# Folding a router's matrix into a low-rank layer's second weights, ternary weights by a sign on ScalarE, and fewer loads at the start

## The edit

The router's matrix (times the norm's weights) is multiplied on the chip, once, with the second layer's full weights (`fold_second`) and with all second low-rank factors (`fold_table`, stored to a small table in DRAM, `t_d`, from which each round loads its rows behind `second_load`). The down product and `finish` then carry eight more columns, which are the logits before the norm; `turn_c`, `router`, `turned` and `logit_out` are gone. GpSimd scales the logits of three rounds, VectorE those of the last. Two matrix pairs (the last two of nine) get their first compare as a sign on ScalarE (`w_sign`) and the second on VectorE after routing, among the first expert tiles (`w_signed`), and the load of `xs` waits for the first of them. On the host the common low-rank factors are laid beside the experts', so that the first loads are fewer; the first row's are issued by SyncE, the second row's by ScalarE. The first round uses three PSUM banks in turn for its hidden blocks instead of two at its start. The last round's `c_chain` stands behind some constants on GpSimd, and its `c_quant` behind the routing on VectorE.

The diff, cut to its core:

```diff
--- before.py
+++ after.py
...
-CC = 10
-W2C = 3 * R + D
+CC = 11
+DG = D + E
+W2C = 3 * R + DG
...
-        first = experts_of(0)
-        a_load(first)
-        for half in range(2):
-            b_load(first, half)
-        sp.dma_start(w2_raw[:, :, 0:R], a["ca2"]).then_inc(q.w2_in, 16)
-        sp.dma_start(w2_raw[:, :, R:], a["w2T"]).then_inc(q.w2_in, 16)
+        sp.sem_inc(q.sync_held, 1)
+        one = sp.value_load(a["ids"][0:1, 0:1], min_val=0, max_val=E - 1)
+        a_load(sp, one, 0)
+        b_load(sp, one, 0)
+        sp.sem_inc(q.sync_held, 1)
+        first = (one, sp.value_load(a["ids"][0:1, 1:2], min_val=0, max_val=E - 1))
+        sp.dma_start(w2_raw[:, :, :], a["w2c"]).then_inc(q.w2_in, 16)
+        second_load(first)
+        w_load(0, 0)
+        sp.wait_ge(q.tab_ok, 2)
+        sp.dma_start(t_d[0:E].rearrange("e r c -> (e r) c"), tab[:, 0, :]).then_inc(q.t_out, 16)
+        sp.dma_start(t_d[E:E + 1].rearrange("e r c -> (e r) c"), tab[0:R, 1, :]).then_inc(q.t_out, 16)
+        w_load(1, 1)
+        sp.wait_ge(q.t_out, 32)
         for k in range(3):
             for b in range(2):
-                sp.dma_start(b2_raw[k * R2 + R:(k + 1) * R2, b, :], a["cb2"]).then_inc(q.cb_in, 16)
-        second_load(first)
-        w_load(0, 0)
-        w_load(1, 1)
+                sp.dma_start(b2_raw[k * R2 + R:(k + 1) * R2, b, D:DG], t_d[E:E + 1].rearrange("e r c -> (e r) c")).then_inc(q.t2_in, 16)
+        table_load(first)
         sp.dma_start(bias_b[:, :], a["bias"].partition_broadcast(P)).then_inc(q.bias_in, 16)
-        sp.dma_start(gw[:, :, :], a["gate_wT"]).then_inc(q.gw_in, 16)
-        sp.dma_start(gnorm[:, :], a["gnorm"]).then_inc(q.gw_in, 16)
...
-        sp.wait_ge(q.w_out, WC * E)
-        sp.dma_start(xs[:, :, :], a["x"].rearrange("(t p) d -> p t d", p=P)).then_inc(q.xs_in, 16)
...
         for m in range(3):
             s_load(m, 0)
             s_load(m, 1)
+            if m == 0:
+                sp.wait_ge(q.w_out, WC * E)
+                sp.dma_start(xs[:, :, :], a["x"].rearrange("(t p) d -> p t d", p=P)).then_inc(q.xs_in, 16)
         for g in range(NF, NE):
...
+        def fold_table():
+            pe.wait_ge(q.gwok, 2)
+            pe.wait_ge(q.b2t_in, 16)
+            for k in range(KD):
+                mm(bank[FB][:, 0:E], b2t_raw[:, k, 0:E, :].rearrange("p e r -> p (e r)"), gw[:, k, :], start=k == 0, stop=k == KD - 1)
+            for k in range(KD):
+                last = mm(bank[FB][0:R, E:2 * E], b2t_raw[:, k, E, :], gw[:, k, :], start=k == 0, stop=k == KD - 1)
+            last.then_inc(q.fold, 1)
+        def fold_second(f):
+            if f == 0:
+                pe.wait_ge(q.wo_in, 16)
+            for k in range(KD):
+                last = mm(bank[FW][:, f * E:(f + 1) * E], wo_raw[:, k, f * P:(f + 1) * P], gw[:, k, :], start=k == 0, stop=k == KD - 1)
+            if f == KF - 1:
+                last.then_inc(q.fold, 1)
...
             first = isinstance(p, int) and p == 0
+            banks = UB0 if first else UB
             for f in range(KF):
-                if f in (2, 3):
+                if first:
+                    need(pe, q.hl, f - 2)
+                elif f in (2, 3):
                     pe.wait_ge(q.hl, KF * p + f - 1)
...
+                    up_main(1, banks)
                     low_rank(0)
+                    up_main(2, banks)
+                    fold_table()
                 if f == 0:
...
-                    up_main(f)
+                if not first or f > 2:
+                    up_main(f, banks)
...
+                if first and 3 <= f < 7:
+                    fold_second(2 * f - 6)
+                    fold_second(2 * f - 5)
...
-                    if 2 <= f < 2 + TP:
-                        turn_c(p - 1, f - 2)
-                    if 3 <= f < 3 + TP:
-                        router(p - 1, f - 3)
...
         with pe.Fori(1, NP - 1) as p:
             feed(p, True, True)
         feed(NP - 1, True, False)
         finish(NP - 1, 2)
         turn_low(NP - 1, 3)
+        w_sum(E - 1, 1)
         finish(NP - 1, 3)
-        w_sum(E - 1, 1)
-        for j in range(TP + 1):
-            if j < TP:
-                turn_c(NP - 1, j)
-            if j:
-                router(NP - 1, j - 1)
-        pe.wait_ge(q.lg_sb, NT)
-        w_sum(E, 0)
...
         sel = sel_b[:, :, :].rearrange("p t e -> p (t e)")
         mm(bank[RB][:, 0:NT * E], triu[:, :], sel, start=True, stop=True)
         mm(bank[RB][:, NT * E:2 * NT * E], ones[:, :], sel, start=True, stop=True).then_inc(q.r_inv, 1)
...
+        act.sem_inc(q.act_held, 1)
+        other = act.value_load(a["ids"][0:1, 1:2], min_val=0, max_val=E - 1)
+        a_load(act, other, 1)
+        b_load(act, other, 1)
...
+        act.dma_start(wo_raw[:, :, :], a["wo1"]).then_inc(q.wo_in, 16)
...
+        act.wait_ge(q.fold, 1)
+        cp(tab[:, 0, :], bank[FB][:, 0:E]).then_inc(q.tab_ok, 1)
+        cp(tab[0:R, 1, :], bank[FB][0:R, E:2 * E]).then_inc(q.tab_ok, 1)
...
+        def w_sign(n, c, odd):
+            if c == 0:
+                act.wait_ge(q.w_half, n - E + 2)
+            fn(w_dst(n)[:, c * F:(c + 1) * F], w_raws[odd][:, c * F:(c + 1) * F], ACT.Sign,
+               scale=-1.0, bias=level_of(n)[:, 4 + c // KD:5 + c // KD]).then_inc(q.w_sgn, 1)
...
-        for j in range(TP):
-            turned(NP - 1, j)
-            if j < WC:
-                w_abs(E, j, 0, NP + 1)
+        act.wait_ge(q.r_sub, 1)
+        fn(rt[1][:, :, :], rt[0][:, :, :], ACT.Exp).then_inc(q.r_exp, 1)
+        for c in range(WC):
+            w_abs(E, c, 0, NP + 1)
         for j in range(TP):
             c_round(NP - 1, j)
-        act.wait_ge(q.r_sub, 1)
-        fn(rt[1][:, :, :], rt[0][:, :, :], ACT.Exp).then_inc(q.r_exp, 1)
+        for c in range(WC):
+            w_sign(E - 1, c, 1)
...
         cp(a_re[:, :, :].rearrange("p k d -> p (k d)"), bank[0][:, :]).then_inc(q.m1e, 1)
         cp(a_im[:, :, :].rearrange("p k d -> p (k d)"), bank[1][:, :]).then_inc(q.m1e, 1)
+        for c in range(WC):
+            w_sign(E, c, 0)
...
+        def w_signed(n, c, odd):
+            cs = slice(c * F, (c + 1) * F)
+            k = c // KD
+            v.wait_ge(q.w_thr, 2 * (n + 1))
+            v.wait_ge(q.w_sgn, WC * (n - E + 1) + c + 1)
+            stt(w_dst(n)[:, cs], w_raws[odd][:, cs], level_of(n)[:, 2 + k:3 + k], w_dst(n)[:, cs], ALU.is_lt, ALU.min).then_inc(q.w_out, 1)
...
-        v.wait_ge(q.c_in, 16 * 6)
         b_split(0)
+        b_split_other()
         low_low(0)
...
-                if prev and 3 <= f < 3 + TP:
-                    logit_out(p - 1, f - 3)
                 if prev and 3 <= f < 3 + WC:
                     w_clip(2 * p - 1, f - 3, 1)
+            if isinstance(p, int) and p == 0:
+                v.wait_ge(q.w2g_h, 1)
+                tt(w2_lo[:, :, GC], bank[FW][:, 0:KF * E].rearrange("p (k c) -> p k c", k=KF), w2_hi[:, :, GC].bitcast(F32), ALU.subtract).then_inc(q.w2g_l, 1)
...
-        c_max(NP - 1, 3)
         w_level(E - 1)
-        for j in range(TP):
-            logit_out(NP - 1, j)
-            if j < WC:
-                w_clip(E - 1, j, 1)
-        w_level(E)
-        for j in range(TP):
-            c_quant(NP - 1, j)
...
-        v.wait_ge(q.lg_sb, NT)
-        v.wait_ge(q.built2, 9)
-        v.wait_ge(q.cch, CC * NP)
-        tt(logits[:, :, :], logits[:, :, :], over(rinv), ALU.mult).then_inc(*done())
+        v.wait_ge(q.csq, NT)
+        v.wait_ge(q.cch, CC * (NP - 1) + 3)
+        v.wait_ge(q.c_done, NT)
+        stt(logits[:, NT - TP:NT, :], c_sb[:, :, D:DG], math.sqrt(D), cst[:, 5, :].rearrange("p (t a) -> p t a", a=1).broadcast_to([P, TP, E]),
+            ALU.mult, ALU.mult).then_inc(*done())
         step()
         red(c16[0][:, :], logits[:, :, :], X, ALU.max).then_inc(*done())
         step()
         tt(rt[0][:, :, :], logits[:, :, :], over(c16[0]), ALU.subtract).then_inc(q.r_sub, 1)
+        c_max(NP - 1, 3)
...
+        for j in range(TP):
+            c_quant(NP - 1, j)
+        w_level(E)
         for k in range(2):
...
-            if i in CLIP_AT:
-                w_clip(E, CLIP_AT.index(i), 0)
+            for n, at in ((E - 1, SEVENTH_AT), (E, CLIP_AT)):
+                for c in range(WC):
+                    if at[c] == i:
+                        w_signed(n, c, n % 2)
...
+            hold(q.t2_in, 96 * (p + 2))
             hold(q.c_ps, TP * p)
             copy(b2_st[:, :, :], b2_raw[:, :, :]).then_inc(q.b2_sp, 1)
...
-        for b_raw in b_raws:
-            for k in range(3):
-                g.dma_start(b_raw[k * R2 + R:(k + 1) * R2, :], a["cb1"]).then_inc(q.c_in, 16)
-        hold(q.ca_in, 16 * 2)
+        g.dma_start(gw[:, :, :], a["gate_wT"]).then_inc(q.gw_in, 16)
+        g.dma_start(gnorm[:, :], a["gnorm"]).then_inc(q.gw_in, 16)
+        g.dma_start(b2t_raw[:, :, :, :], a["b2t"]).then_inc(q.b2t_in, 16)
         a_split(0)
...
-            ts(v2, ssq, 1.0 / D, 1e-6, ALU.mult, ALU.add).then_inc(q.cch, 1)
-            hold(q.cch, n + 9)
```

(110 more changed lines are left out.)

103 lines of the change are left out of this document (46 added, 57 removed).

## The program it belongs to

```python
# 1. conditional layer, low rank beside the full weights (R = 16 common, 16 of the row's expert)
h = relu(x @ wi.T + 2*(x @ common_wi_a.T) @ common_wi_b.T + 2*(x @ Wa[e].T) @ Wb[e].T)
c = h @ wo.T + 2*(h @ common_wo_a.T) @ common_wo_b.T + 2*(h @ Oa[e].T) @ Ob[e].T
# 2. router and ternary experts on c
logits = (rmsnorm(c) * gate_norm_w) @ gate_w.T            # 8 experts
top2 weights of softmax(logits), capacity 320 per expert, position by cumsum over the tokens
out = shared_mlp(c) + sum of weight_e * mlp_e(c)          # weights quantised to -1, 0, 1 per matrix
x = x + out
# 3. three dense networks mixed by a gate, then a filter in the frequency domain
x = x + ffn(cond2(x))
```

## The kernel as it stood

| | before |
|---|---|
| time, median of 3 runs | 626.42 us (625.12 to 629.93) |
| profiled execution | 627.31 us, its span 625.6 us |
| TensorE busy | 549.1 us (88% of the span) |
| VectorE, ScalarE, GpSimd busy | 386.4, 286.2, 174.5 us |
| first 37.1 us of the span | TensorE busy 19.93 us, DMA engines 71% busy |
| 37.1 to 151.5 us (rounds) | TensorE busy 112.87 us, VectorE 88.15 us |
| 151.5 to 189.7 us (routing) | TensorE busy 22.86 us, VectorE 28.89 us |
| 189.7 to 240 us (first experts) | TensorE busy 37.62 us, VectorE 39.80 us |

### One profiled run, no edit

One profiled execution on the slowest core, in us unless ns is written; L12 is line 12 of the kernel. 1 busy time (PEld: TensorE's weight loads), 2 busy tenths in 40 slices (PEclk: granted clock), 3 DMA queues, 4 the chain that ended last, 5 costly groups with the idle time before them and its releaser, 6 DMA issues.

```text
span 625.6 us, 9833 instructions
## 1 busy us (share of the span) xinstructions
PE 549.1 (88%) x3262; PEld 461.2 (74%) x3262; DVE 386.4 (62%) x655; ACT 286.2 (46%) x591; POOL 174.5 (28%) x247
## 2 busy tenths in 40 slices
PE   2799999998746688886798999999999999999983
PEld 2588898987632255564586898889987899878982
DVE  2357978885787788898654723745258453583314
ACT  2446656555415598896443423532245222451210
POOL 4373728140606772438600050001400010000000
PEclk9789999999586599999998998999999999999986
DMA  7833454435152311111362312312224020330001
GB/s 168 299 101 103 144 152 143 117 102 154 66 202 81 117 32 52 51 59 52 95 213 97 134 46 90 102 34 102 55 80 134 0 101 0 102 102 17 18 1 34
DMA packets 31756, 58.67 MB, mean 94 GB/s; under 512 B 7907, under 2 KB 19269, under 8 KB 31717
## 3 DMA queue, kind: packets, MB, share of 16 engines
q1 hardware_dynamic: 27988, 50.66, 25.4%
q0 software_dynamic: 2368, 5.91, 3.8%
q10 hardware_dynamic: 1360, 1.61, 0.9%
HBM read 52.39 MB, written 5.78 MB: 93 GB/s over the span
## 4 chain that ended last, share of the span: by engine, by line
PE 68%; DVE 15%; issue 6%; ACT 4%; POOL 3%; DMA 1%; SPq 1%; DVEq 0%; ACTq 0%; POOLq 0%
PE bank L796 22%; PE bank L768 15%; PE bank L775 7%; PE bank L613 6%; PE bank L563 3%; PE bank L717 3%; DVE hf L1394 2%; PE bank L823 2%; PE bank L806 2%; PE bank L736 2%; ACT g_sb L1019 1%; DVE wq L1152 1%; PE bank L727 1%; DVE wq L1154 1%; SPq L358 1%
## 5 line engine op out<-in xcount | busy, mean ns | idle before, releaser
L1500 DVE SCALAR_TENSOR_TENSOR ring_lo<-bank,ring_hi 128x512 fp32r<-128x512 f32 x96 | 66.1, 690 | 121.9 <-ACT ring_hi L1095 121.7
L1095 ACT ACTIVATE ring_hi<-bank 128x512 fp32r<-128x512 f32 x96 | 57.2, 598 | 160.6 <-PE bank L768 95.0
L796 PE MATMUL bank<-ring_hi,sw 128*128 128x512 f32 x256 | 91.2, 397 | 2.7 <-DVE nets L1439 2.3
L768 PE MATMUL bank<-x_hi,sw 128*128 128x512 f32 x256 | 91.4, 403 | 1.6 <-DVE x_lo L1430 1.6
L796 PEld LDWEIGHTS bank<-ring_hi,sw 128*128 128x128 f32 x256 | 48.6, 190 | 15.9 <-issue 5.1
L768 PEld LDWEIGHTS bank<-x_hi,sw 128*128 128x128 f32 x256 | 49.0, 192 | 13.0 <-DVE x_lo L1430 1.8
L1757 POOL TENSOR_TENSOR xs<-gat,bias_b 128x1024 f32 (+1 forms) x3 | 7.3, 2428 | 158.9 <-DVE gat L1389 158.9
L768 PE MATMUL bank<-x_lo,sw 128*128 128x512 f32 x128 | 51.4, 401 | 0.0
L796 PE MATMUL bank<-ring_lo,sw 128*128 128x512 f32 x128 | 50.8, 397 | 0.0
L1494 DVE TENSOR_TENSOR tw_lo<-raw,tw_hi 128x1024 fp32r<-128x1024 f32 x32 | 39.1, 1223 | 8.8 <-ACT tw_hi L1089 8.4
L613 PE MATMUL bank<-w_hi,h_hi 128*128 128x288 f32 x128 | 39.3, 307 | 1.3 <-issue 1.3
(11 more groups left out here) (266 smaller groups left out, 1429.4 us busy)
## 6 DMA issues: line engine op xcount, KB each, us to landing
raw<-in_wi SPq DMA_DIRECT2D x16, 512.0 KB, 3.3
raw<-in_wo SPq DMA_DIRECT2D x16, 512.0 KB, 3.5
w_raw<-in_gT SPq DMA_DIRECT2D x10, 512.0 KB, 4.1
w_odd<-in_gT SPq DMA_DIRECT2D x8, 512.0 KB, 3.7
raw<-in_sw SPq DMA_DIRECT2D x8, 512.0 KB, 4.0
w_raw<-in_dT SPq DMA_DIRECT2D x5, 512.0 KB, 3.3
y_d<-ys SPq DMA_DIRECT2D x20, 128.0 KB, 1.7
w_odd<-in_dT SPq DMA_DIRECT2D x4, 512.0 KB, 4.0
```

What stands on the lines that cost most here:

```text
L768: last = mm(out[:, :], w[:, k, fs], x[:, k, :], start=m == 0, stop=m == len(seq) - 1)
L796: last = mm(bank[AC[m]][:, cs], w[:, f, ms], x[:, cs], start=f == 0 and t == 0 and b != 1, stop=f == KF - 1 and t == 2, skip_group_check=True)
L1095: fn(ring[st % 3][0][:, :], bank[HB[st % 3]][:, :], ACT.Relu).then_inc(q.h4h, 1)
L1500: stt(lo[:, :], bank[HB[st % 3]][:, :], 0.0, hi[:, :].bitcast(F32), ALU.max, ALU.subtract).then_inc(q.h4l, 1)
```

## Expected

The prediction took three places on the path to change: start 2 us, rounds 3 us and routing 4 us gained, first expert tiles about even, 9 us in sum. It forecast 617.0 us, 8 times in 10 between 611.0 and 623.5.

## On the chip

Change in run time: -0.51%.

| | before | changed |
|---|---|---|
| time, median of 20 runs | 626.58 us (624.31 to 630.34) | 623.23 us (619.10 to 628.16) |
| ratio, 95% interval | | 0.9949 [0.9927, 0.9971] |
| profiled execution, its span | 627.31, 625.6 us | 622.29, 620.5 us |
| TensorE busy | 549.1 us | 537.2 us |

What follows compares the result with a forecast made beforehand.

Steps and rivals of the forecast that it cites:

- The start: Up to the first down product: fewer loads and the second row's split on VectorE, less the folded table's wait; 2 us gained.
- the 37.1 us: Start of the first down product in the kernel before, after a 1.33 us wait for GpSimd.
- The rounds: Three rounds: turns and router products leave TensorE, against wider down products and VectorE's clips; 3 us gained.
- the 0.13 us a tile: Down products in the rounds: eight more columns on 288, some 3%, cost about 0.13 us each, 0.4 us a round.
- the 2 us a round: Turns and router products leaving TensorE in each of three rounds, with the waits for c_t and logits: about 2 us each.
- the 4.1 us of waits: TensorE's waits for c_t and logits, 4.1 us in total, expected to go with the turns and router products.
- The routing: After the rounds: logits ready near 158 instead of 167.0 us, prefix sums held by the Fourier filter; 4 us gained.
- The first expert tiles: After routing: six single compares replace three pairs, about even.
- a danger to the split weights behind it: Among expert tiles: the later 8 us xs load holds up split weights; with a 6 us table stall, 630 us.

Runs made afterwards that it cites:

- the second execution: The unedited changed kernel, profiled again in the last experiment and timed beside the kernel before on another chip: ratio 0.9958 [0.9931, 0.9984].

## Review

### Why the prediction was wrong

The forecast of 9 us was 2 us at the start, 3 in the rounds, 4 in the routing and nothing among the first expert tiles, which gives 617.4 us and was put down as 617.0. The main cause of the small result: the change gains what was forecast, and more, in the rounds and in the routing, some 8.7 us, but it loses in two places where a gain or nothing was forecast, at the start (1.0 us in one profiled execution, 3.7 us in another) and among the first expert tiles (2.3 us). At the beginning of the third stage 5.4 and 2.9 us are left, and the times say 3.2 us.

**The start, forecast 2 us faster, was 1.0 to 3.7 us slower; this is the step that failed most.** The prediction took the loads and GpSimd's split of the second row's factor to be the limit, and asked of the fold only whether its weights and its table would arrive in time. They did: the table's split ends at 35.2 us, before the first down product at 38.1. The old limit did go: from its first product to the first down product TensorE stood idle for 2.4 us instead of 6.8. What was left out is TensorE's own work and what ScalarE was given to do. TensorE started 3.2 us later and was then busy for 22.1 us instead of 19.9 (24.7 in the second execution).

Sixteen small fp32 matmuls of the fold of the second weights stand in its chain, four groups of 0.79 us, 3.2 us, and the fold of the table adds 0.53 us. With the sixteen cut to a single one, which leaves the logits wrong, the first down product came at 35.61 us, 2.5 us sooner; there it waited for GpSimd's split of the table, the next limit. The later start is ScalarE's: it was given the second row's index to read, so it split x at 10.03 us instead of 5.99 and TensorE started at 13.61 us instead of 10.43. With the index and its loads back on SyncE TensorE started at 10.58 us and was 1.9 us ahead at the fourth hidden block (22.38 us instead of 24.26). Its first down product still came at 39.38 us, since the granted clock fell to about 0.5 for some 7 us; what the edit is worth without such a fall was not separated.

**The clock decides 2.7 us of the start, and no term of the sum had it.** Two executions of the same changed kernel had a granted clock of 1.00 (2.4 GHz) and of 0.56 (nearly all at 1.2 GHz) from 24 to 30 us, after TensorE had been busy for 3.32 and 3.06 of the 4 us before. TensorE got through 35 matmuls or 21, and the first down product came at 38.13 or 40.85 us. The kernel before had such a fall as well: its granted clock was 0.57 from 20 to 24 us and 0.72 from 24 to 30, after TensorE had been busy for 2.58 of the 6 us before. So the 37.1 us from which the prediction counted hold a loss of this kind too, and what a single profile shows of the start is partly luck. What sets off the fall was not tried. Where the clock fell in the 20 timed runs was not recorded, but the mean granted clock of each was: 0.944 or more in the twelve fastest (to 624.07 us), 0.940 or less in the five slowest (from 626.57 us).

The Trainium skill, "TensorE: Matmul & The Clock Gate", section "What's actually happening", says that recent activity sets the clock, between 1.2 and 2.4 GHz, and that the number of matmuls at the lower level at a kernel's start varies from run to run. The two executions agree with that: at the start 12 matmuls of 512 columns come 0.43 us apart in one and 9 in the other (7 in the kernel before), and later ones 0.23 us apart.

**The rounds, forecast 3 us, gave 4.65 us (100.91 to 96.26 us).** The mechanism was right: the waits for the turned tile and the logits are gone, and the wider down products cost 0.10 us a tile, 3.19 us for 24 matmuls before and 3.29 after, 0.4 us a round as forecast (the 0.13 us a tile that the prediction named would make 0.5). What was undersized is what the turns and router products cost in each round; 1.55 us a round came off instead of 1. TensorE's busy time in the three rounds fell from 99.42 to 92.95 us, 2.2 us a round with the wider columns paid, where 2 less 0.4 had been forecast. Its idle time rose by 1.8 us, from 1.5 to 3.3, since it now waits 2.5 us for VectorE's part of the second low-rank factor (`low2t`). The prediction had taken about as much off for VectorE, without a number: its own terms make 4.8 us if the waits are within the 2 us a round, and it counted 3. Of the 4.1 us of waits that the prediction counted for the rounds only 1.3 lie in them; the others come behind the last round.

**The routing, forecast 4 us, gave 4.0 us (51.59 to 47.55 us), by the mechanism named.** The last logits were there 12.1 us earlier, 8.5 us of it within this stretch, where 9 had been forecast, but the prefix sums had to wait for the filter, 5.09 us instead of 1.76. That this wait is the price, and not a sign of something else, is shown by the sums put ahead of the filter: with that edit alone they began at 161.97 instead of 166.54 us and the first expert tile at 177.46 instead of 181.94, and the kernel's ratio to the one before was 0.9835 instead of 0.995.

**The first expert tiles, forecast about even, lost 2.3 us (115.19 to 117.51 us).** The prediction counted VectorE's compares and saw the later load of `xs` only as a danger to the split weights behind it. It fell on the gathers instead. Before, that load was through 8.3 us after 171.5 us, long before the first gather at 190.1. Now it waits for the seventh expert's compares and is issued at 189.27 us, beside the gathers: from the end of the fifth gather's issue to TensorE's start it took 6.0 us instead of 2.4, and TensorE waited 8.8 us instead of 3.4. With the load moved behind the second pair of split weights it took 2.4 us again, the wait was 5.2 us and the stretch 114.77 us, and the ratio 0.9881 [0.9851, 0.9911], against 0.9958 [0.9931, 0.9984] for the changed kernel on another chip. The Trainium skill, "DMA: Bandwidth & Descriptors", section "Queues, rings and completion order", says that each DMA engine goes round-robin between its queues, a packet at a time; the trace agrees in so far as the gathers were slowed and not stopped. The rest of the longer wait, 1.8 us, is GpSimd's: its first five gathers took 8.9 us to issue instead of 7.1. Why the issue was slower was not tried, nor where the stretch won back the 3.1 us by which it grew less than the wait.

**What stays open.** From the third stage on nothing was changed, and yet that part took from 320.8 to 323.9 us in the eight profiled executions, with short falls of the granted clock in some. So single profiles cannot be set against each other to better than some 3 us at the end, and the sum of stage differences (5.4 us in one execution, 2.9 in another) agrees with the 3.2 us of the timed runs only within that. Against the changed kernel's 0.9958 the ratios make 4.8 us of the later load, 7.7 us of the sums ahead of the filter and 6.1 us of the cut fold. Their profiles reach the third stage only 3.8, 3.3 and 1.5 us before the first profile of the changed kernel, though 6.3, 5.7 and 4.0 us before the second; how much of the difference is the clock's was not settled. What moving the second row's index is worth in time was not settled either: with it alone the ratio was 0.9897 [0.9859, 0.9935], and in the two kernels with the later `xs` load it made 1.1 us at the first down product.

### What to carry to other kernels

When a change takes a stage's limit away, price the next limit with the work that the change itself adds to that engine: here loads and a split were removed and 3.2 us of small fp32 matmuls put on the engine that then bounds the round. A profile taken in one execution can hold a fall of the clock that another does not; take a stage's time from more than one before forecasting a change of a few microseconds in it. A large load that is off the path is not free to move: look at what else uses the DMA engines at the new place, above all gathers that an engine is about to wait for. An engine that gets a small duty at the start (an index to read) gives up everything behind it in its order; ask what its next instruction feeds.

### What the runs showed of the hardware

The granted clock can differ between two executions of one kernel at the same place, 1.00 and 0.56 over 6 us, and the difference stays: 2.7 us at the first down product, 2.5 us at the third stage, 261 us later. The row of the granted clock is no full account of the speed: in the changed kernel the first matmuls of 512 columns start 0.43 us apart and later ones 0.23 us apart, and the granted clock is shown as 1.00 for both. Gathers of 128 rows, with the same instruction, took from 0.94 to 2.0 us to issue on GpSimd and from 2.4 to 7.1 us to land in the eight profiled executions. The fifth one landed in 6.8 us beside the 2 MB load of `xs` and in 3.2 us with that load behind it; what made the issue slower was not tried.
